# Graph attention with sorted edges: the selection matrix built by four per-partition-scalar comparisons in place of one broadcast comparison

### What does this kernel compute?

```python
rowEmbeds, colEmbeds = embeds[rows], embeds[cols]
q = (rowEmbeds @ qTrans).reshape(e, h, hd)
k = (colEmbeds @ kTrans).reshape(e, h, hd)
v = (colEmbeds @ vTrans).reshape(e, h, hd)
att = jnp.clip(jnp.einsum('ehd,ehd->eh', q, k), -10.0, 10.0)
expAtt = jnp.exp(att)
attNorm = segment_sum(expAtt, rows)[rows]
att = expAtt / (attNorm + 1e-08)
res = segment_sum((att[:, :, None] * v).reshape(e, d), rows) + embeds
out = layernorm(res) * ln_scale + ln_bias
x = layernorm(x + out)
```

### What was edited?

The column numbers 0 to 127 (`iota16`, bf16) are compared with each edge's place in its block. Before, one `tensor_tensor` did this for four tiles, both operands broadcast, the places read as int32. Now four `tensor_scalar` do it, one a tile, with the place as an fp32 scalar of each partition. ScalarE writes these scalars into a new tile, `ring_loc`, with one more small activation a quad, and it is this one now that signals that the ring entry is ready.

```diff
+        ring_loc = sb("ring_loc", [P, 4, G], f32)
...
-                act.activation(ring[:, j, :, :], quad_columns(q), ACT.Copy).then_inc(ring_ready, 1)
+                act.activation(ring[:, j, :, :], quad_columns(q), ACT.Copy)
+                act.activation(ring_loc[:, j, :], tiles_i[:, bass.ds(q * G, G)], ACT.Copy).then_inc(ring_ready, 1)
...
-                oh = onehot[:, j % 4, :].rearrange("p (g n) -> p g n", g=G)
-                dve.tensor_tensor(oh, iota16[:, :].unsqueeze(1).to_broadcast([P, G, P]),
-                                  ring[:, j % 4, R_LOC, :].unsqueeze(2).to_broadcast([P, G, P]), ALU.is_equal
-                                  ).then_inc(oh_ready, 1)
+                for t in range(G):
+                    ins = dve.tensor_scalar(onehot[:, j % 4, t * P:(t + 1) * P], iota16[:, :],
+                                            ring_loc[:, j % 4, t:t + 1], None, ALU.is_equal)
+                ins.then_inc(oh_ready, 1)
```

### What did one profiled run look like?

The page is one execution under the profiler, slowest core; times in us unless marked ns, Lnnn a source line. Parts: engine busy times, 40 slices in busy tenths (PEclk is TensorE's granted clock), DMA queues, the critical chain, the costliest instruction groups (busy, mean ns, idle before and its releaser), DMA issues.

```text
span 5176.7 us, 88866 instructions
## 1 busy us (share of the span) xinstructions
PE 2983.2 (58%) x17001; PEld 2661.1 (51%) x17002; DVE 3795.6 (73%) x8860; ACT 1637.7 (32%) x4136; POOL 3381.6 (65%) x3288
## 2 busy tenths in 40 slices
PE   0212546666666666666666666666666666666640
PEld 0212335555556655556555555555556565555540
DVE  9999986666666666666666666666666666666668
ACT  7785432222222222222222222222222222222225
POOL 0000027777777777777777777777777777777755
PEclk9556877777777777777777777777777777777755
DMA  0000223333333333333333333333333333333363
GB/s 34 0 0 22 85 68 100 100 99 99 100 99 99 99 100 98 99 99 100 99 100 99 99 99 99 100 99 101 100 101 99 99 99 98 99 100 99 99 68 85
DMA packets 208263, 458.72 MB, mean 89 GB/s; under 512 B 53994, under 2 KB 104678, under 8 KB 208102
## 3 DMA queue, kind: packets, MB, share of 16 engines
q0 software_dynamic: 154752, 422.78, 29.3%
q1 hardware_dynamic: 53478, 35.58, 2.3%
HBM read 438.90 MB, written 19.25 MB: 89 GB/s over the span
## 4 chain that ended last, share of the span: by engine, by line
POOL 24%; issue 24%; DVE 23%; DMA 23%; PE 3%; DVEq 2%; ACT 1%; POOLq 1%; SPq 0%; ACTq 0%
POOL kv L387 24%; DMA kv<-kv_rows,ring 22%; DVE keys L720 5%; DVE keys L721 4%; DVE acc L877 4%; DVE wgt L869 2%; PE psum L642 1%; DVE att L862 1%; DVE att L857 1%; PE psum L652 1%; DVE keys L966 1%; DVE keys L736 1%; DVE keys L737 1%; DVE keys L953 1%; PE psum L586 1%
## 5 line engine op out<-in xcount | busy, mean ns | idle before, releaser
L387 POOL DMA_INDIRECT kv<-kv_rows,ring x3224 | 3270.6, 1014 | 1250.3 <-issue 923.1
L642 PE MATMUL psum<-q_nodes,onehotT 128*128 x6448 | 1276.4, 359 | 1494.9 <-ACT onehotT L507 1490.6
L642 PEld LDWEIGHTS psum<-q_nodes,onehotT 128*128 128x128 f32 x6448 | 1079.1, 253 | 1685.1 <-issue 1685.1
L853 DVE TENSOR_TENSOR prod<-kv,psum 128x512 f32<-128x512 f32 x806 | 553.9, 687 | 1188.1 <-DMA kv<-kv_rows,ring 1131.7
L652 PE MATMUL psum<-wgt,onehot 128*128 128x136 f32 x6448 | 1328.8, 369 | 8.1 <-DVE wgt L869 8.1
L652 PEld LDWEIGHTS psum<-wgt,onehot 128*128 128x128 f32 x6448 | 1197.3, 269 | 9.0 <-DVE wgt L869 9.0
L501 ACT ACTIVATE wgt<-att 128x32 f32<-128x32 f32 x806 | 184.7, 229 | 3169.2 <-DVE att L862 2510.8
L877 DVE TENSOR_TENSOR acc<-acc,psum 128x136 f32 x3224 | 939.8, 291 | 124.7 <-PE psum L652 0.7
L869 DVE TENSOR_TENSOR wgt<-kv,wgt 128x512 f32<-128x512 f32 x806 | 557.5, 692 | 38.4 <-issue 35.1
L844 DVE TENSOR_TENSOR onehot<-iota,ring 128x512 bf16<-128x512 bf16 x806 | 550.8, 684 | 0.0
L857 DVE TENSOR_REDUCE att<-prod 128x32 f32<-128x512 f32 x806 | 546.9, 679 | 0.1
(11 more groups left out here) (101 smaller groups left out, 1015.7 us busy)
## 6 DMA issues: line engine op xcount, KB each, us to landing
kv<-kv_rows,ring POOLq DMA_INDIRECT x3224
kv_rows<-wgt SPq DMA_DIRECT2D x98, 128.0 KB, 1.7
kv<-in_x SPq DMA_DIRECT2D x26, 448.0 KB, 4.2
out<-keys SPq DMA_DIRECT2D x13, 448.0 KB, 3.3
acc<-in_src SPq DMA_DIRECT2D x1, 1562.5 KB, 6.9
acc<-in_dst SPq DMA_DIRECT2D x1, 781.5 KB, 9.9
acc<-in_dst SPq DMA_DIRECT2D x1, 781.0 KB, 8.4
kv<-in_x SPq DMA_DIRECT2D x2, 384.0 KB, 3.7
```

The costliest lines, as they stand in the source:

```text
L387: pool.indirect_dma_start(kv[:, j, t, :], None, kv_dram, bass.IndirectOffsetOnAxis(ap=ring[:, j, R_IDX, t:t + 1], axis=0)).then_inc(gather ...
L642: ins = pe.matmul(bank(2 + j % 2)[:, t * D:(t + 1) * D], onehotT[:, j % 2, t * P:(t + 1) * P], q_nodes[:, bass.ds(at[t], D)], start=True, ...
L853: dve.tensor_tensor(p, kv[:, j % 4, :, 0:D], ps, ALU.mult).then_inc(chain_v, 1)
```

### How fast was the old version?

| | before |
|---|---|
| measured time, median of 3 runs | 5180.76 us (5175.96 to 5182.07) |
| span of the profiled execution | 5176.7 us |
| VectorE (DVE) busy | 3795.6 us (73%) |
| GpSimd (POOL) busy | 3381.6 us (65%) |
| TensorE (PE) busy | 2983.2 us (58%) |
| ScalarE (ACT) busy | 1637.7 us (32%) |
| the comparison (L844) | 806 of them, 550.8 us |
| first and last comparison start at | 733.2 us and 4988.3 us |

### What was predicted before the run?

The prediction took GpSimd's back-to-back indirect gathers to bound the edge loop. Of 222 us lost to lengthened gathers, it expected 100 or 170 us gained, took 130, and forecast 5,050 us, range 4,975 to 5,170.

### What happened to the run time?

Change in run time: -4.0%.

The changed kernel takes 4971.51 us (median of 4 runs, 4970.84 to 4971.9) against 5181.41 us for the kernel before in the same comparison: a ratio of 0.9597, 95% interval 0.9583 to 0.9611, so 4.0% faster. The prediction had said faster, but its 5,050 us was too high and its range, 4,975 to 5,170, began 3.5 us above the measured time.

A forecast was written before the change was run, and what follows sets the result against it.

The forecast's parts named there:

- the direction: Whole kernel: faster by over 0.2% at chance 0.80, within 0.2% at 0.07, slower by over 0.2% at 0.13.
- GpSimd sets the pace, and that the comparison touches the kernel only through the gathers: Edge loop: 3,224 gathers of 1014 ns bound it; VectorE's busy time is off the path, a shorter comparison alone worth nothing.
- The size of the loss: GpSimd's gathers: 3224 x (1.014 - 0.945) = 222 us lost to gathers longer than usual.
- nearly all of the loss was the comparison's own: Gathers overlapping the bf16 comparison: nearly all of the 222 us put down to it, 0.28 us a quad.
- the fp32 weighting holds nothing: VectorE's weighting in the edge loop: a gather overlapping it lasted 0.94 us, against 1.45 us with the comparison.
- what the change leaves of the loss of 222 us: Gathers after the split: between 100 and 170 us gained depending on the case, taken as 130 us.
- GpSimd can't get in between the pieces: Gathers during the four comparison pieces: held throughout, so 222 us become 120 and 100 us are gained.
- the square of the length: Gathers held by the comparison: without getting in between, loss scales as length squared, (0.5 / 0.68)^2 = 0.54.
- Four pieces back to back in 0.4 to 0.6 us: VectorE's split comparison: four bf16 operations of 128 columns at 0.10 to 0.15 us each, 0.4 to 0.6 us together.
- the other case: Gathers during the four pieces: GpSimd gets in between, the loss is a fourth or less, 170 us gained.
- The strongest way to the other side: Four pieces hold GpSimd 0.85 us; loss grows to 347 us, kernel about 5,305 us; chance of slower by over 0.2% 0.13.
- ScalarE's additional copy costs nothing: ScalarE in the edge loop: the additional small copy, about 0.2 us a quad, falls into its idle time.

### Why the direction was right and the size too small

The main cause: the change frees GpSimd, not VectorE. The edge loop runs at the pace of GpSimd's 3,224 indirect gathers. A gather that begins while a VectorE operation with both inputs in SBUF is running, or the one-input bf16 comparison of the change, waits for the end of that operation. Split and shortened, the comparison leaves gaps: a gather takes 950 ns instead of 1014, which over 3,224 of them is the measured 206.4 us of GpSimd time, in a span that shrank by 207.1 us. With the two-input comparison split into four and nothing else changed, the kernel took 5010.18 us, though the comparison then lasted 0.90 us instead of 0.68. With one one-input comparison of 348 ns, not split (all four tiles compared with the places of the first), it took 4984.91 us, so either half of the change brings most of the gain alone.

**That GpSimd sets the pace, and that the comparison touches the kernel only through the gathers: right.** VectorE's busy time grew by 54.6 us and the kernel became 209.9 us faster. The gap from one gather to the next stayed at 0.303 to 0.306 us.

**The size of the loss, 222 us from gathers longer than 0.945 us: right,** as the most that could be gained. The changed kernel gained 206 of it.

**That nearly all of the loss was the comparison's own, and that the fp32 weighting holds nothing: wrong.** The prediction rested on one gather of 0.94 us that overlapped a weighting; that weighting had begun 0.02 us after the gather, and whoever begins first is not held. Between 800 and 4700 us the weighting held 190 gathers for 86.1 us, the comparison 393 for 117.5 us. Split the weighting alone, and the kernel takes 5132.1 us.

**The term that failed: what the change leaves of the loss of 222 us.** The prediction put it at 120 us if GpSimd can't get in between the pieces, at a fourth or less, some 50 us, if it can, and took a value between, 92 us (130 gained). Left were 222 - 206 = 16 us. Three things were mis-sized.

- GpSimd does get in between back-to-back operations; no mean of two cases was due. What counts is the length of a piece, not of all together: with one, two and four two-input pieces of 684, 420 and 286 ns the comparison held gathers for 117.5, 77.3 and 36.1 us, and with the four one-input pieces of the change for 6.4.
- The loss falls faster than with the square of the length. One one-input operation of 348 ns in place of one of 684 held 11.2 us instead of 117.5, a tenth, where the square gives (348 / 684)^2, a fourth. An operation holds only a gather that begins a little after it (0.035 us at least, in the kernel before) and more than 0.125 us before its end; that fixed part takes more from a short operation than from a long one.
- The weighting's part went too, from 86.1 to 3.5 us, though the weighting was not touched. With the comparison in two pieces of 420 ns it was already at 8.0 us. A long hold moves the gathers against VectorE's work, and the weighting of a later quad then falls on the start of a gather; without the long holds it hardly ever does (14 gathers instead of 190); it then begins in the first 0.65 us after a gather's start in 762 of 778 cases, against 491 of 739 in the kernel before. The two are coupled both ways: with the weighting alone split, the comparison's part grew from 117.5 to 151.6 us. That the shift carries the one to the other from quad to quad is the reading of these counts; no run set the offset by hand.

**Four pieces back to back in 0.4 to 0.6 us: wrong, but it bore only on the case that GpSimd can't get in between, which didn't come.** They last 0.74 us together. In that case the prediction's own square, (0.74 / 0.68)^2 = 1.18, would have made the loss larger, not smaller; so the direction came out right through the other case alone. The strongest way to the other side, four pieces of together 0.85 us that hold GpSimd all that time, supposed a length near the true one; it failed because GpSimd is let in between. The four two-input pieces even last 0.90 us, and that kernel gained 168 us.

**ScalarE's additional copy costs nothing: right** as far as one run shows; with it and the whole comparison the kernel took 5177.21 us, within the spread of the kernel before.

The Trainium skill, "SBUF — State Buffer", section "Who interferes with whom", says that VectorE and GpSimd share a pair of SBUF ports as a lock held for a whole instruction, that a VectorE operation with two SBUF inputs takes part in it against GpSimd instructions that read SBUF, and that the one that issued first has it. This case's traces agree: held gathers end 0.82 us after the operation's end, and products with one input in PSUM and reductions held none of 191 and 690. The same section reports that `tensor_tensor` had not been seen to stall a DMA issued by GpSimd; here it held an indirect one by up to 1.47 - 0.945 = 0.52 us, and the measurement decides. Which access inside the gather waits, no run here shows.

### What carries over to other kernels?

Where GpSimd issues indirect DMAs back to back and sets the pace, look at how their length varies against the mean (here 0.945 to 1.47 us), and find what VectorE is doing at the instant that the long ones begin; cut VectorE's long operations with two SBUF inputs, or one-input bf16 ones like the comparison here, into pieces, even if they take longer together. Test such a rule on who began first, over many instructions; two rows can show the opposite. And count on a stall that goes away taking others with it: here the comparison's own loss was 117.5 of 203.6 us, and making it harmless left 9.9.

### What was not expected of the hardware?

- Back-to-back VectorE operations let GpSimd in at their boundaries: a gather that began in the middle of four pieces of 0.74 us together took 0.94 to 1.01 us, and one that began in a whole comparison of 0.68 us up to 1.46 us.
- The hold is decided within about 0.125 us of a gather's start. An operation that ends sooner doesn't hold it, and once the gather has begun first it is free: a weighting that began 0 to 0.6 us after a gather's start lengthened none of 488 in the kernel before beyond 0.96 us, and a whole comparison that began 0.64 to 1.0 us after it none of 369. As a weighting that begins less than 0.125 us after the gather is already running at that instant and still doesn't hold it, VectorE seems to take what it holds some time after its recorded start; no run here measures that time by itself.
- The one-input bf16 comparison needs (348 - 250) / (512 - 128) = 0.26 ns a column, the two-input one (684 - 286) / 384 = 1.04 ns, four times as much. By the Trainium skill, "VectorE: DVE Perf Modes", section "Why `tensor_tensor` can't do 2×_2P or 4×", `tensor_tensor` can't reach the fourfold rate, as it needs the second read port for its second tensor; the trace agrees, in that the operation four times as fast is the one with one source. But a piece of 128 columns still costs (0.74 - 0.25) / 3 = 0.16 us from start to start, so split in four the fast kind is as slow as the slow kind whole.
